# Latent attention without a scaling pass, output folds ahead of it, causal keys and values behind it

### What is the reference?

```python
def _L1_xattn_ref(hidden_q, kv_c, ...):            # 16 heads of 128, latent width 64
    q_hk = (hidden_q @ Wq.T).reshape(b, s, H, K)
    q_big = jnp.einsum('bshk,hkq->bshq', q_hk, w_kc_q)
    kv_rope = kv_c * cos[None] + _rotate_half(kv_c) * sin[None]
    q_r = jnp.einsum('bshq,hqr->bhsr', q_big, W_qr)
    k_r = jnp.einsum('bld,hdr->bhlr', kv_rope, W_kr)
    attn = jax.nn.softmax(jnp.einsum('bhsr,bhlr->bhsl', q_r, k_r), axis=-1)
    ctx_c = jnp.einsum('bhsl,bld->bhsd', attn, kv_rope)
    ctx_lat = jnp.einsum('bhsd,hkd->bshk', ctx_c, w_kc_kv)
    return ctx_lat.reshape(b, s, H * K) @ Wo.T

def _L3_xattn_ref(q, latent_kv, Wq, Wkv_expand, Wout):   # only the part that the change moves
    kv = latent_kv @ Wkv_expand.T
    k, v = jnp.split(kv, 2, axis=-1)
...
x = x + jnp.tanh(g_xattn[1]) * _L1_xattn_ref(_layernorm(x), ctx, ...)
x = x + jnp.tanh(g_ffn[1])   * _L1_ffn_ref(_layernorm(x), ...)
x = x + jnp.tanh(g_xattn[2]) * _L2_xattn_ref(_layernorm(x), ctx, ctx, ...)
```

### Which lines change?

The pass that scales the probabilities of the latent layer is gone, and with it the accumulation of row sums in the exponentials. The unscaled probabilities are transposed; the values product is followed by VectorE's division. For the divisor the same transposed probabilities are multiplied by a block of ones of 64 columns into the other half of the bank, so that each column's sum stands in every row. VectorE takes the reciprocal of that 128x256 block and multiplies. The four output folds stand behind the experts, where the causal keys and values stood; these stand now in three later waits: keys 0 and 1 around the transposes of the ternary layer, values ahead of those of the grouped attention, with their evacuations on ScalarE at the same places. The queries are made in four parts of two pairs and not in two of four. Some `keep_busy` products go, others come. The loads of the fold weights are issued ahead of `w3` and of the causal weights. Bank numbers in `all_fills` follow the new order (left out below).

```diff
@@ -316,15 +316,15 @@
             experts(NG - 1)
+            for n in range(4):
+                sp.dma_start(out1[n], a["out1"][n]).then_inc(out_loaded[n], 16)
             sp.dma_start(w3[:, 0:full, :], a["w3T"][0:P * full, :].rearrange("(p c) d -> p c d", c=full)) \
...
             sp.dma_start(w3[0:H1 - full * P, full, :], a["w3T"][full * P:H1, :]).then_inc(down_loaded, 16)
+            for dst, name in ((kT2[:, :], "kT2"), (mask[:, :], "mask")):
+                sp.dma_start(dst, a[name]).then_inc(side_loaded, 16)
             sp.dma_start(wk_3[:, :], a["wk_3"]).then_inc(kv3_loaded, 16)
             sp.dma_start(wv_3[:, :], a["wv_3"]).then_inc(kv3_loaded, 16)
-            for n in range(4):
-                sp.dma_start(out1[n], a["out1"][n]).then_inc(out_loaded[n], 16)
-            for dst, name in ((kT2[:, :], "kT2"), (mask[:, :], "mask")):
-                sp.dma_start(dst, a[name]).then_inc(side_loaded, 16)
             sp.dma_start(V2, a["values_2"]).then_inc(late_loaded, 16)
@@ -497,13 +497,18 @@
             weight_sum(2, w3)
-            act.wait_ge(pool_consts, 1)
-            for k in range(2):
+            for n in range(ITEMS):
+                output_weights_out(n)
+
+            def causal_keys_out(k):
                 bank = wait_filled(act, "k3", k)
...
                                ACT.Identity, bias=gates[:, 9:10], scale=HD ** -0.5).then_inc(drained[bank], 1)
-            heads = lambda t: lambda ps: ps[:, t * D:(t + 1) * D].rearrange("p (h d) -> p h d", h=NH)
-            evacuate(("v3", 0), *[(V3[:, t, :, 0:HD], heads(t)) for t in range(2)])
+
+            def causal_values_out():
+                act.wait_ge(pool_consts, 1)
+                heads = lambda t: lambda ps: ps[:, t * D:(t + 1) * D].rearrange("p (h d) -> p h d", h=NH)
+                evacuate(("v3", 0), *[(V3[:, t, :, 0:HD], heads(t)) for t in range(2)])
             def exponents(n):
@@ -513,33 +518,32 @@
                         last = act.activation(PR[:, n, k * S:(k + 1) * S], PS[:, bank, i * S:(i + 1) * S], ACT.Exp,
-                                              bias=NM[:, n, k:k + 1], scale=RS[:, :],
-                                              accum_out=DEN[:, n, k:k + 1])
+                                              bias=NM[:, n, k:k + 1], scale=RS[:, :])
                     last.then_inc(drained[bank], 1)
...
             def latent_attention():
-                def values_out(n):
-                    evacuate(("latent", "v", n), (OT[:, n % 2, :], lambda ps: ps[:, 0:2 * P]))
-
+                def queries_out(n):
+                    evacuate(("latent", "q", n),
+                             (qT[:, 2 * n:2 * n + 2, :], lambda ps: ps[:, 0:2 * P].rearrange("p (i s) -> p i s", i=2)))
+
+                queries_out(0)
+                queries_out(1)
                 exponents(0)
-                output_weights_out(1)
+                queries_out(2)
+                queries_out(3)
+                exponents(1)
                 turned_out("latent", 0, 0)
-                exponents(1)
-                output_weights_out(2)
-                values_out(0)
+                turned_out("latent", 0, 1)
                 exponents(2)
                 turned_out("latent", 1, 0)
-                output_weights_out(3)
                 exponents(3)
-                values_out(1)
                 turned_out("latent", 2, 0)
...
                 turned_out("latent", 3, 0)
-                values_out(2)
-                values_out(3)
+                turned_out("latent", 3, 1)
             def turned_queries(phase, j):
@@ -562,13 +566,6 @@
             turn_out("latent")
-            def query_out(what, k, dst, first):
-                evacuate(("latent", what, k),
-                         (dst[:, first:first + 4, :], lambda ps: ps.rearrange("p (i s) -> p i s", i=4)))
-
-            query_out("q", 0, qT, 0)
-            query_out("q", 1, qT, 4)
-            output_weights_out(0)
             latent_attention()
@@ -578,7 +575,9 @@
             last.then_inc(bf16_ready, 1)
+            causal_keys_out(0)
             turn_out("ternary")
+            causal_keys_out(1)
             for k in range(3):
@@ -600,6 +599,7 @@
             centred_out("wb", (wb_2, 0))
+            causal_values_out()
             evacuate(("shared", "turn", 0), (XTP, lambda ps: ps.rearrange("p (c s) -> p c s", c=4)))
@@ -791,21 +791,16 @@
                                   AX, ALU.max, negate=True).then_inc(drained[bank], 1)
-            def inverse(phase, n):
-                wait_drained(dve, phase, "s0", n)
-                wait_drained(dve, phase, "s1", n)
-                return dve.reciprocal(DEN[:, n, :], DEN[:, n, :])
-
-            def scale(n):
-
-                link(inverse("latent", n))
-                rows = PR[:, n, :].rearrange("p (k s) -> p k s", k=HG)
-                dve.tensor_tensor(rows, rows, DEN[:, n, :].unsqueeze(2).to_broadcast([P, HG, S]), ALU.mult) \
-                    .then_inc(probs_ready, 1)
-
             def turned_out(phase, n, x):
...
                 dve.tensor_copy(PT[:, x, n * 512:(n + 1) * 512], PS[:, bank, :]).then_inc(drained[bank], 1)
+
+            def latent_values_out(n):
+                bank = wait_filled(dve, "latent", "v", n)
+                inverses = gated[:, (n % 2) * 2 * P:(n % 2 + 1) * 2 * P]
+                link(dve.reciprocal(inverses, PS[:, bank, 2 * P:4 * P]))
+                dve.tensor_tensor(OT[:, n % 2, :], PS[:, bank, 0:2 * P], inverses, ALU.mult) \
+                    .then_inc(drained[bank], 1)
             def by_block(t):
@@ -842,17 +837,15 @@
             maxima(1)
-            scale(0)
+            maxima(2)
             signs(2)
-            turned_out("latent", 0, 1)
-            maxima(2)
-            scale(1)
-            signs(3)
             maxima(3)
             turned_out("latent", 1, 1)
-            scale(2)
-            scale(3)
-            turned_out("latent", 3, 1)
+            latent_values_out(0)
+            signs(3)
+            latent_values_out(1)
+            latent_values_out(2)
+            latent_values_out(3)
             add_output("latent", TG[:, 1:2])
@@ -1164,23 +1157,30 @@
             weight_means(1, 3)
-            pe.wait_ge(kv3_loaded, 32)
-            for k in range(2):
+            for n in range(ITEMS):
+                fold_out(n)
+
+            def causal_keys(k):
+
+                pe.wait_ge(kv3_loaded, 32)
                 bank = begin("k3", k)
...
                 end(last, "k3", k)
-            bank = begin("v3", 0)
-            for t in range(2):
-                last = mm(PS[:, bank, t * D:(t + 1) * D], ctxT[:, t * P:(t + 1) * P], wv_3[:, :], start=True, stop=True)
-            end(last, "v3", 0)
+
+            def causal_values():
+
+                bank = begin("v3", 0)
+                for t in range(2):
+                    last = mm(PS[:, bank, t * D:(t + 1) * D], ctxT[:, t * P:(t + 1) * P], wv_3[:, :], start=True, stop=True)
+                end(last, "v3", 0)
             def latent_turned(n):
                 banks = [begin("latent", f"t{t}", n) for t in range(2)]
-                keep_busy(2, banks[0])
-                pe.wait_ge(probs_ready, n + 1)
+                wait_drained(pe, "latent", "s0", n)
+                wait_drained(pe, "latent", "s1", n)
                 for t in range(2):
@@ -1189,6 +1189,7 @@
             def latent_scores(n):
+                wait_drained(pe, "latent", "q", n)
                 banks = [begin("latent", f"s{x}", n) for x in range(2)]
@@ -1202,11 +1203,13 @@
                 bank = begin("latent", "v", n)
-                for t in range(2):
-                    for e in range(2):
-                        at = n * 512 + e * 2 * P
-                        last = mm(PS[e * DC:(e + 1) * DC, bank, 0:2 * P], VV[:, t, :], PT[:, t, at:at + 2 * P],
-                                  start=t == 0, stop=t == 1, skip_group_check=True)
+                for sums in (1, 0):
+                    for t in range(2):
+                        for e in range(2):
+                            at = n * 512 + e * 2 * P
+                            last = mm(PS[e * DC:(e + 1) * DC, bank, sums * 2 * P:(sums + 1) * 2 * P],
+                                      ones[:, 0:DC] if sums else VV[:, t, :], PT[:, t, at:at + 2 * P],
+                                      start=t == 0, stop=t == 1, skip_group_check=True)
                 end(last, "latent", "v", n)
@@ -1223,57 +1226,54 @@
             turn("latent")
-            keep_busy(2, 1)
+            keep_busy(3, 6)
             wait_drained(pe, "latent", "turn", 0)
-            def latent_queries(x):
-
-                bank = begin("latent", "q", x)
-                for i in range(4):
-                    pair = 4 * x + i
+            def latent_queries(n):
+
+                bank = begin("latent", "q", n)
+                for i in range(2):
+                    pair = 2 * n + i
                     for c in range(2):
...
                                   start=c == 0, stop=c == 1)
```

(44 more changed lines are left out.)

### What did one profiled run look like?

One profiled execution on the slowest core, in us unless ns is written; L12 is line 12 of the kernel. 1 busy time (PEld: TensorE's weight loads), 2 busy tenths in 40 slices (PEclk: granted clock), 3 DMA queues, 4 the chain that ended last, 5 costly groups with the idle time before them and its releaser, 6 DMA issues.

```text
span 172.8 us, 3168 instructions; the slowest of 8 cores (170.0 to 172.8 us)
## 1 busy us (share of the span) xinstructions
PE 160.3 (93%) x1268; PEld 128.1 (74%) x1268; DVE 86.6 (50%) x237; ACT 58.2 (34%) x132; POOL 17.0 (10%) x45
## 2 busy tenths in 40 slices
PE   7899999899999999999697999898999997999983
PEld 5576888799999999887365679896576865466681
DVE  0799900351443235952899615724646650913651
ACT  2135233311011127243788732412054022052220
POOL 1283001500000000010000003003000202000010
PEclk9999999958999999999999999999999999999999
DMA  5899999999999998175000000000000000000000
GB/s 61 248 287 315 336 339 353 333 342 358 308 338 326 270 372 290 40 224 207 2 4 0 2 0 4 0 0 0 4 0 4 0 0 0 4 0 0 4 0 30
DMA packets 6813, 23.35 MB, mean 135 GB/s; under 512 B 1016, under 2 KB 2768, under 8 KB 6032
## 3 DMA queue, kind: packets, MB, share of 16 engines
q1 hardware_dynamic: 6800, 23.16, 41.8%
HBM read 23.03 MB, written 0.13 MB: 134 GB/s over the span
## 4 chain that ended last, share of the span: by engine, by line
PE 78%; DVE 8%; ACT 4%; DMA 3%; issue 3%; POOL 2%; SPq 1%; DVEq 0%; ACTq 0%; POOLq 0%
PE PS L1125 14%; PE PS L1138 6%; PE PS L1387 6%; PE PS L1065 6%; PE PS L1057 3%; PE PS L1285 3%; DMA less<-in_rope 3%; PE PS L1358 3%; PE PS L1013 2%; PE PS L1219 2%; PE PS L1235 2%; PE PS L1208 2%; PE PS L1186 2%; PE PS L1403 2%; PE PS L1412 2%
## 5 line engine op out<-in xcount | busy, mean ns | idle before, releaser
L1125 PEld LDWEIGHTS PS<-XT,WE 128*128 128x128 f32 x200 | 25.8, 209 | 0.3
L1125 PE MATMUL PS<-XT,WE 128*128 128x128 f32 x200 | 26.1, 293 | 0.0
L1065 PE MATMUL PS<-ones 128*128 128x128 f32 x130 | 22.6, 312 | 1.1 <-DVE absum L668 1.1
L1065 PEld LDWEIGHTS PS<-ones 128*128 128x128 f32 x130 | 19.2, 216 | 4.7 <-issue 3.5
L421 ACT ACTIVATE WE<-PS 128x512 f32<-128x512 f32 (+4 forms) x22 | 9.8, 449 | 25.6 <-PE PS L1369 11.2
L355 POOL TENSOR_TENSOR RS<-MV,eps 128x1 f32<-128x1 f32 x8 | 1.8, 228 | 127.7 <-DVE MV L634 127.7
L790 DVE TENSOR_REDUCE arena<-PS 128x4 f32<-128x1024 f32 x8 | 9.2, 1217 | 7.1 <-PE PS L1358 7.1
L752 DVE SCALAR_TENSOR_TENSOR gated<-early,PS 128x512 f32<-128x512 f32 (+2 forms) x7 | 4.4, 631 | 15.7 <-ACT early L487 11.8
L1138 PE MATMUL PS<-WE,early 128*128 128x256 f32 x50 | 12.0, 383 | 0.0
L487 ACT ACTIVATE early<-PS 128x512 f32<-128x512 f32 (+2 forms) x7 | 3.9, 553 | 21.7 <-PE PS L1125 21.7
L1387 PE MATMUL PS<-WE,arena 32*128 32x128 f32 x128 | 10.9, 296 | 0.0
(11 more groups left out here) (220 smaller groups left out, 254.7 us busy)
## 6 DMA issues: line engine op xcount, KB each, us to landing
WE<-in_experts SPq DMA_DIRECT2D x5, 1536.0 KB, 29.1
arena<-in_out SPq DMA_DIRECT2D x4, 640.0 KB, 20.6
arena<-in_mix SPq DMA_DIRECT2D x4, 576.0 KB, 10.1
arena<-in_wq SPq DMA_DIRECT2D x4, 512.0 KB, 13.1
arena<-in_w SPq DMA_DIRECT2D x1, 1408.0 KB, 26.7
WE<-in_experts SPq DMA_DIRECT2D x1, 1152.0 KB, 16.6
WE<-in_experts SPq DMA_DIRECT2D x1, 768.0 KB, 29.7
arena<-in_w3T SPq DMA_DIRECT2D x1, 640.0 KB, 28.4
```

The costliest lines, as they stand in the source:

```text
L1065: mm(PS[:, bank, 0:P], ones[:, :], ones[:, :], start=True, stop=True)
L1125: last = mm(PS[:, bank, f * P:(f + 1) * P], w[:, c, f * P:(f + 1) * P], XT[:, c, :], start=c == 0, stop=c == 1)
```

### How long did it take before?

| | |
|---|---|
| time, median of 3 (range) | 174.34 us (173.53 to 174.55) |
| profiled execution: its own time | 174.9 us |
| its span, slowest core (all cores) | 172.8 us (170.0 to 172.8) |
| TensorE busy (PE) | 160.3 us, 93% |
| TensorE weight loads (PEld) | 128.1 us, 74% |
| VectorE busy (DVE) | 86.6 us, 50% |
| ScalarE busy (ACT) | 58.2 us, 34% |
| GpSimd busy (POOL) | 17.0 us, 10% |
| chain that ended last, by engine | PE 78%, DVE 8%, ACT 4%, DMA 3%, issue 3%, POOL 2% |
| mean granted clock of the cores | 0.98 to 1.0 |

### What was predicted before the run?

It took TensorE to bound the kernel where the change acts. A start 1.4 us later, a layer 3.5 us shorter, then keys plus 0.7 and values plus 0.9 us gave minus 0.4 us: 173.9 us, range 172.0 to 176.2 us.

### Did it help?

Change in run time: +0.73%.

| | before | after |
|---|---|---|
| time, median of 15 runs (range) | 174.43 us (173.53 to 174.80) | 175.88 us (174.58 to 177.53) |
| ratio, with its 95% interval | | 1.0073 (1.0049 to 1.0097) |
| profiled execution: its own time | 174.9 us | 174.65 us |
| its span (slowest core) | 172.8 us | 172.6 us |
| TensorE / VectorE / ScalarE busy | 160.3 / 86.6 / 58.2 us | 160.9 / 88.3 / 56.1 us |

The profiled execution of after is one of its fastest, so its span hides the loss; the stretches of single cores show it.

What follows compares the result with a forecast made beforehand.

Steps and rivals of the forecast that it cites:

- the sum behind the latent layer: Behind the latent layer: returning keys cost plus 0.7 us and values plus 0.9 us.
- a tail: Slower side: late w3 holds up TensorE's queue and a slow reciprocal delays each item, 176.5 us; slower by over 1%: 0.16.
- TensorE bounds the latent stretch, with 2.7 us of waits to give back: Latent stretch: TensorE busy 22.28 of 25.00 us; only 2.7 us are waits, of which some 2 us should vanish.
- The layer starts 1.4 us later: Ahead of the latent layer: keys and values (2.8 us) leave, four folds (4.2 us) come into an already full wait.
- The layer itself is 3.5 us shorter: Inside the latent layer: folds minus 4.2, doubled values product plus 4.0, fillers minus 1.3, waits some 2 us less.
- The keys cost 0.7 us behind the layer: Behind the latent layer: keys' evacuation queues on ScalarE after the mask, ahead of the transposed input, plus 0.7 us.
- The values cost 0.9 us ahead of the grouped attention: Values (0.88 us) stand ahead of transposes that started right behind a full TensorE, plus 0.9 us.
- The late load of w3 and the slow reciprocal as the way to the slower side, 176.5 us: Late w3 holds up its sum and TensorE's queue, each item waits for the reciprocal; slower by over 1%: 0.16.

### Why was the prediction wrong?

The main cause of the loss is two side effects of the change. Its work alone comes out level on a core at full clock, and they come on top. The latent output was put into PSUM bank 0, which the centred weights behind it use first: 0.91 us on every core. And w3 was loaded behind the fold weights, so that on some cores TensorE stood idle at the end of the experts, 0.5 to 2.0 us on three cores of the profiled execution. With both put right and all else of the change kept, the kernel took 172.98 us against 174.28 us of before (medians of all executions); with both in, 175.88 us against 174.43 us. The forecast was 173.9 us, a gain of 0.4 us; the measured time is in its range of 172.0 to 176.2 us, but on the other side of before. The step that failed is the sum behind the latent layer: it put the new bank numbers at nothing, without a reason, and held the late w3 for a tail. A second term of like size was missing inside the layer, the slow reciprocal. That the time lies in the range is luck in part: the start of the layer was put 0.6 us too late, which hid some of this.

- **TensorE bounds the latent stretch, with 2.7 us of waits to give back.** Right on the core that was read. What it missed: on six of the eight cores of before TensorE's clock was also halved for some 3.4 us behind one of these waits, 1.7 us more per core (30.5 us for the layer in place of 28.9). The change ends that on all cores. Reading one core, the slowest, hid it: that core had lost its clock earlier (granted clock 0.50 from 33.7 to 40.5 us), and not here.
- **The layer starts 1.4 us later.** Measured 0.8 us (4.09 to 4.86 us from the weight sums to the first query). The term was mis-sized: four folds in a row take 3.67 us, not four times the 1.04 us that a single one takes between other steps, and 0.2 us of the wait had been empty.
- **The layer itself is 3.5 us shorter.** Measured 2.6 us at full clock. TensorE's work fell by 1.2 us where 1.5 was forecast, and its waits by 1.4 us where 2 was. What holds the last output is the reciprocal, which the sum put at nothing: 1.75 us for 128x256, where a copy of the same block takes 0.42 us. With a copy in its place, and no fillers ahead of the last output, the layer was another 1.33 us shorter, which is more than the 0.9 us that were missing. With that and both side effects still in, the kernel was level with before: ratio 0.9981 (0.9945 to 1.0016), from five of twelve executions. The Trainium skill, page "VectorE: DVE Perf Modes", section "First, the fixed hardware budget", says that a reciprocal runs as an iterated divide with a repeat count of 8. The trace agrees that it is slow, with 4.2 times a copy.
- **The keys cost 0.7 us behind the layer.** Measured 0.8 us for the keys (4.65 to 5.44 us, also when they were moved alone). But the stretch grew by 1.7 us, to 6.35 us: the step that failed is that the bank numbers were taken for bookkeeping. The reuse of bank 0 makes the centred weights wait for VectorE's sum; that wait is 0.67 us of idle TensorE. With the latent output in bank 1 and nothing else changed, the stretch took 5.44 us on all eight cores, 0.91 us less.
- **The values cost 0.9 us ahead of the grouped attention.** Measured 1.1 us (11.19 to 12.30 us), on TensorE and on ScalarE's evacuation of them.
- **The late load of w3 and the slow reciprocal as the way to the slower side, 176.5 us.** This was named as the unlikely way, and the measured 175.88 us is near its price. The late w3 came true, on three of the eight cores of the profiled execution. The reciprocal is slow, but it is not what each item waits for; only the last of the four is waited for. It was a mistake to hold the late load for a tail: the load order is in the diff, four loads of 640 KB went ahead of one that a wait of TensorE hangs on, and before the change ScalarE was done with the sum over w3 only 1.7 us ahead of TensorE's need for it (70.19 and 71.85 us on core 1).

Per core at full clock the measured terms add up: plus 0.8, minus 2.6, plus 0.8 and 1.1 for keys and values, in all plus 0.1 us, and plus 0.9 us for the bank makes plus 1.0 us. The terms of the forecast come to minus 0.5 us (it says minus 0.4, since it rounds on the way). The stall on w3 comes on top, on some cores. How much of the 1.45 us of the median each of the two faults takes isn't settled: with w3 alone put right the ratio to before was 1.0031 (0.9987 to 1.0076), with the bank alone 1.0049 (1.0002 to 1.0097), and the time is that of the slowest of eight cores.

### What carries over to other kernels?

Work moved into a wait is free only for the part of the wait that is still empty: the 2.8 us of keys and values left a place where they cost 1.1 us and went to two that were nearly full, where they cost 1.9 us, 0.8 us net with nothing else changed. When buffers and load order change along with the work, check them as terms of their own: who uses the freed bank next, and what hangs on the load that was overtaken. And read all cores before a sum is made of one: here the slowest one hid a loss of 1.7 us that six others had, and that the change ended.

### What did the runs show of the hardware that was not expected?

- Idle time of TensorE can cost twice. On core 7 of before the granted clock was 0.58 in a 2 us stretch right behind an idle time of 1.71 us behind the scaling pass, with half as many products per microsecond, so it was at the lower of the two levels, 1.2 GHz, for most of it. With the latent output in bank 1 alone, it was 0.59 over 3 us on one core behind a stall of 1.75 us on a load. But idle time of this length does not always do it. Cores 0 and 1 of before had the same 1.71 us in the latent layer and kept the clock at 1.00; so did TensorE behind stalls of 1.97 us (core 7 of the changed kernel), 2.50 and 2.59 us (two cores of the one with the output in bank 1). So the same wait costs 1.7 us more on one core and nothing more on another. The Trainium skill, page "TensorE: Matmul & The Clock Gate", section "What's actually happening", says that the slow clock is the default and that activity releases it. The two falls above agree with that: each came behind idle time, and the clock was back at 1.00 after some 3.4 us in which TensorE was busy.
- A reciprocal of 128x256 from PSUM takes 1,754 ns on VectorE, a copy 422 ns and a product with another tile 424 ns.
- Four folds in a row took 0.92 us each; one between other steps took 1.04 us.
- With keys and values moved alone, two cores of a die ran at a granted clock of 0.81 from the latent layer to the end in the profiled execution (mean 0.89, spans of 181.9 us), while core 4 kept 1.00 and ended at 170.0 us. Two or more cores near 0.89 or lower were seen in all six executions of that kernel, in two of four of the one with five filler products in the idle stretch, in four of ten with the latent output in bank 1 alone, and in four of twelve with the copy for the reciprocal. None were seen in the 15 of the changed kernel, in the ten with w3 first or in the six with both side effects put right. What sets this off stays open.
